# Second norm, routing, residuals and gates moved from VectorE to ScalarE, GpSimd and TensorE; key columns zeroed in three parts

**Trace summary.** One profiled execution on the slowest core, in us unless ns is written; L12 is line 12 of the kernel. 1 busy time (PEld: TensorE's weight loads), 2 busy tenths in 40 slices (PEclk: granted clock), 3 DMA queues, 4 the chain that ended last, 5 costly groups with the idle time before them and its releaser, 6 DMA issues. The chain is left out here.

```text
span 240.0 us, 5568 instructions; the slowest of 8 cores (236.7 to 240.0 us)
## 1 busy us (share of the span) xinstructions
PE 218.1 (91%) x1642; PEld 193.4 (81%) x1642; DVE 213.2 (89%) x867; ACT 163.4 (68%) x515; POOL 130.7 (54%) x259
## 2 busy tenths in 40 slices
PE   7998999899979999999997998979997898897996
PEld 6986787789758888797877886977896897896895
DVE  3589999999999999999999999999999999603684
ACT  2346887767756995877875979766744788554471
POOL 3821999954403766253973666873703686548100
PEclk9999999999999999999999999999998899999999
DMA  4792000000000000000000000000000000000000
GB/s 117 171 290 80 1 1 3 1 4 1 0 0 3 1 3 1 3 0 0 1 4 0 4 11 0 4 0 0 4 0 0 15 1 0 3 0 1 3 11 11
DMA packets 3635, 4.53 MB, mean 19 GB/s; under 512 B 643, under 2 KB 3213, under 8 KB 3606
## 3 DMA queue, kind: packets, MB, share of 16 engines
q1 hardware_dynamic: 3174, 3.87, 5.9%
q10 hardware_dynamic: 432, 0.31, 0.5%
HBM read 3.92 MB, written 0.26 MB: 17 GB/s over the span
## 5 line engine op out<-in xcount | busy, mean ns | idle before, releaser
L572 DVE MATCH_REPLACE8 WORK<-TOPV,WORK 128x48 f32<-128x48 f32 (+29 forms) x180 | 76.5, 432 | 0.0
L564 DVE MAX8 TOPV<-WORK 128x8 f32<-128x48 f32 (+29 forms) x180 | 70.8, 436 | 0.0
L1071 PE MATMUL pO<-VX,PT 128*128 128x128 f32 x320 | 46.6, 278 | 0.7
L1028 PE MATMUL pS<-KT,QB 128*128 128x128 f32 (+24 forms) x116 | 40.2, 428 | 4.7 <-ACT S L800 3.4
L1071 PEld LDWEIGHTS pO<-VX,PT 128*128 128x128 f32 x320 | 40.9, 192 | 2.0 <-ACT PT L835 1.9
L1059 PE MATMUL pT<-minus_ident,WORK 128*128 128x128 f32 x252 | 37.2, 279 | 1.4 <-ACT WORK L827 1.2
L471 POOL TENSOR_TENSOR rsum<-ORAW,minus_one 128x4 f32<-128x4 f32 x15 | 15.2, 1012 | 40.4 <-ACT ORAW L840 40.4
L491 POOL TENSOR_TENSOR fu<-fa,fc 128x128 f32<-128x128 f32 x39 | 17.9, 458 | 31.6 <-ACT fc L902 26.7
L1059 PEld LDWEIGHTS pT<-minus_ident,WORK 128*128 128x128 f32 x252 | 32.4, 193 | 3.2 <-ACT WORK L827 2.9
L835 ACT ACTIVATE PT<-pT 128x128 f32<-128x128 f32 (+3 forms) x64 | 27.9, 437 | 10.1 <-PE pT L1059 8.8
L800 ACT ACTIVATE S<-pS 128x80 f32<-128x80 f32 (+29 forms) x58 | 23.4, 404 | 12.7 <-PE pS L1029 12.7
(11 more groups left out here) (175 smaller groups left out, 452.0 us busy)
## 6 DMA issues: line engine op xcount, KB each, us to landing
w_w<-in_w SPq DMA_DIRECT2D x3, 832.0 KB
w_wmod_cols<-in_wmod_cols ACTq DMA_DIRECT2D x2, 128.0 KB, 4.0
xres<-in_x SPq DMA_DIRECT2D x4, 64.0 KB, 2.9
out<-osum SPq DMA_DIRECT2D x4, 64.0 KB, 1.5
xin<-in_x SPq DMA_DIRECT2D x1, 192.0 KB, 5.0
w_wmod_rows<-in_wmod_rows SPq DMA_DIRECT2D x1, 128.0 KB
xin<-in_x SPq DMA_DIRECT2D x1, 64.0 KB, 2.7
w_ident<-in_ident SPq DMA_DIRECT2D x1, 64.0 KB, 3.3
```

The source lines that it names most:

```text
L564: dve.max(TOPV[:, slot, k, 8 * r:8 * r + 8], src[:, slot, k, 0:n]).then_inc(s["search"], 1)
L572: dve.match_replace(out=WORK[:, slot, k, 0:n], in_to_replace=TOPV[:, slot, k, 8 * r:8 * r + 8], in_values=src[:, slot, k, 0:n], imm_value= ...
L1028: pe.matmul(bank[:, 0:wide], QB[:, j, :, :], KT[:, g, 0:wide], start=True, stop=False)
L1071: ins = pe.matmul(pO[:, VW * k:VW * k + VW], PT[:, H % 2, P * c:P * c + P], VX[:, c, k % NG, :], start=c == 0, stop=c == blocks - 1)
```

**Starting point.**

| | us |
|---|---|
| time, median of 3 runs | 241.0 (240.46 to 242.37) |
| profiled execution, slowest core's span | 240.0 |
| PE (TensorE) busy | 218.1, 91% |
| PEld (its weight loads) busy | 193.4, 81% |
| DVE (VectorE) busy | 213.2, 89% |
| ACT (ScalarE) busy | 163.4, 68% |
| POOL (GpSimd) busy | 130.7, 54% |

**Computes.**

```python
    h = _layernorm(x) * (1 + ca) + sa
    x = x + ga * attention(h)       # causal, the TOP = 32 largest scores of each row, 16 heads
    h = _layernorm(x) * (1 + cb) + sb
    x = x + gb * ffn(h)

def attention(x):
    scores = einsum('bhqd,bhkd->bhqk', q, k) / sqrt(8), causal
    vals, idx = lax.top_k(scores, 32)
    attn = softmax(scores kept at idx, -inf elsewhere)
    return (attn @ v) @ Wo.T + bo

def ffn(xf):                        # 8 experts, hidden 176, and a shared one
    scores = softmax(xf @ gate_w.T)
    _, idx = lax.top_k(scores + gate_b, 2)
    rw = zeros.at[rows, idx].add(take_along_axis(scores, idx))
    h = silu((xf @ w1 + b1) * (xf @ w3 + b3))
    return sum_e rw_e * (h @ w2 + b2) + shared_expert(xf)
```

**Modification.** For chunks 0 to 2, TensorE adds the residuals (two products with the identity), ScalarE copies the sum out and sums rows and squares, GpSimd finishes the norm and does the routing but for the maximum and its index. GpSimd also scales the first norm's later inputs and forms the gates; ScalarE takes the second pair of modulations. The final chunk keeps the work on VectorE. GpSimd's one memset of columns 128 to 511 behind step 0 becomes three of 128 columns behind steps 1, 5 and 9. The places in `CHUNK_WORK` change. The core of the diff:

```diff
-CHUNK_WORK = {(5, 2): (('project', 0),), (6, 0): (('root', 0),), (6, 3): (('norm', 0),), (7, 0): (('router', 0),), (9, 1): (('project', 1),), ...
-BESIDE = {1: ((4, 'inputs', 0),), 6: ((22, 'norm', 0),), 7: ((4, 'scale', 0), (19, 'logits', 0), (30, 'route', 0)), ...
+CHUNK_WORK = {(5, 1): (('project', 0),), (5, 2): (('lift', 0),), (5, 3): (('square', 0), ('root', 0)), (6, 1): (('norm', 0),),
+              (6, 3): (('router', 0),), (7, 1): (('pick', 0),),
+              (9, 0): (('project', 1),), (9, 1): (('lift', 1),), (9, 2): (('square', 1), ('root', 1)), (10, 0): (('norm', 1),),
+              (10, 2): (('router', 1),), (11, 0): (('pick', 1),),
+              (13, 0): (('project', 2), ('lift', 2)), (13, 2): (('square', 2), ('root', 2)), (13, 3): (('norm', 2),),
+              (14, 1): (('router', 2),), (14, 2): (('pick', 2),),
...
+BESIDE = {6: ((28, 'logits', 0),), 7: ((12, 'route', 0),), 10: ((18, 'logits', 1),), 11: ((6, 'route', 1),),
+          14: ((14, 'logits', 2), (28, 'route', 2))}
+ZEROED_BEHIND = (1, 5, 9)
...
@@ GpSimd
+            for q in range(1, NQ):
+                pool.tensor_scalar(xn1[:, q, :], xin[:, q, :], nmean1[:, q:q + 1], rstd1[:, q:q + 1], ALU.add, ALU.mult)\
+                    .then_inc(s["ln1"], 1)
...
+            def minus_mean(c):
+                pool.wait_ge(s["lifted"], c + 1)
+                pool.tensor_scalar(nmean2[:, :], sum2[:, :], -1.0 / D, 1.0, ALU.mult, ALU.mult).then_inc(s["ln2"], 1)
+            def scale_2(c):
+                pool.wait_ge(s["squared"], c + 1)
+                pool.tensor_scalar(var2[:, :], ssq2[:, :], 1.0 / D, EPS, ALU.mult, ALU.add).then_inc(s["ln2"], 1)
+                pool.wait_ge(s["ln2"], 3 * c + 2)
+                pool.tensor_tensor(rstd2[:, :], var2[:, :], minus_half[:, 0:1], ALU.pow).then_inc(s["ln2"], 1)
+                pool.wait_ge(s["ln2"], 3 * c + 3)
+                pool.tensor_scalar(xn2[:, :], x2[:, c, :], nmean2[:, :], rstd2[:, :], ALU.add, ALU.mult).then_inc(s["xn2_done"], 1)
+            def biased_scores(c):
+                pool.wait_ge(s["rexp_done"], c + 1)
...
+            def pick(c):
+                pool.wait_ge(s["top"], 2 * c + 2)
...
+                pool.tensor_tensor(rw[:, 0:E], score[:, :], rhit[:, 0, :], ALU.mult).then_inc(s["rw_done"], 1)
...
-                if st == 0:
+                if st in ZEROED_BEHIND:
+                    block = ZEROED_BEHIND.index(st) + 1
                     for buffer in (E1, WORK):
                         for h in range(DEEP):
-                            pool.memset(buffer[:, h, :, P:N], 0.0).then_inc(s["zeroed"], 1)
-                elif st == 1:
+                            pool.memset(buffer[:, h, :, P * block:P * block + P], 0.0).then_inc(s["zeroed"], 1)
+                if st == 1:
                     spread(2 * BLOCKS, 3 * BLOCKS)
+                    gate_rows()
@@ VectorE: norm_2, scale_2, routing and finish of chunks 0 to 2, other_inputs and gate_rows go; this stays for them
+            def logits_max(c):
+                dve.wait_ge(s["log_full"], c + 1)
+                dve.tensor_reduce(rneg[:, :], MID[:, 0:E], AX_X, ALU.max, negate=True).then_inc(s["rneg_done"], 1)
+            def top_two(c):
+                dve.wait_ge(s["route"], c + 1)
+                dve.max(rtop[:, :], rbias[:, :]).then_inc(s["top"], 1)
...
@@ ScalarE
+            def lift(c):
+                act.wait_ge(s["y_full"], c + 1)
+                act.activation(x2[:, c, :], MID, ACT.Copy, accum_out=sum2[:, :]).then_inc(s["lifted"], 1)
+            def square(c):
+                act.wait_ge(s["ln2"], 3 * c + 1)
+                act.activation(xn2[:, :], x2[:, c, :], ACT.Square, bias=nmean2[:, :], accum_out=ssq2[:, :]).then_inc(s["squared"], 1)
+            def finish(c):
+                act.wait_ge(s["y2_full"], c + 1)
+                act.activation(osum[:, c, :], pY[:, 0:D], ACT.Copy).then_inc(s["fin_done"], 1)
@@ TensorE
             def project_out(c):
-                pe.matmul(MID[0:w, :], OT[:, 0:w], woT_ga[:, :], start=True, stop=True).then_inc(s["y_full"], 1)
+                if c < FINAL:
+                    pe.wait_ge(s["xres_ready"], NC_)
+                    pe.matmul(MID, ident[:, :], xres[:, c, :], start=True, stop=False)
+                pe.matmul(MID, OT[:, :], woT_ga[:, :], start=c == FINAL, stop=True).then_inc(s["y_full"], 1)
             def biases(c):
-                pe.matmul(pY[0:w, 0:D], rwT[:, c % 2, 0:w], b2_gb[:, :], start=False, stop=True).then_inc(s["y2_full"], 1)
+                ins = pe.matmul(pY[:, 0:D], rwT[:, c % 2, :], b2_gb[:, :], start=False, stop=c == FINAL)
+                if c < FINAL:
+                    ins = pe.matmul(pY[:, 0:D], ident[:, :], x2[:, c, :], start=False, stop=True)
+                ins.then_inc(s["y2_full"], 1)
```

More of the change, by code:

```diff
@@ L174, in pieces @@
                 yield "slot", st
+        yield "finish", FINAL - 1
 def expert_slots():
@@ L192, in group_rows, with blocks_of @@
     return slice(QH * DH * g, QH * DH * (g + 1))
+ZEROED_BEHIND = (1, 5, 9)
+def blocks_of(st):
+    return st * STEP_QUERIES // P
 def after(eng, sem, value):
@@ L278, in build_program @@
         meanvar2 = sb("meanvar2", [P, 2])
+        nmean1 = sb("nmean1", [P, NQ])
+        sum2 = sb("sum2", [P, 1])
+        nmean2 = sb("nmean2", [P, 1])
+        ssq2 = sb("ssq2", [P, 1])
+        var2 = sb("var2", [P, 1])
+        score = sb("score", [P, E])
         rstd2 = sb("rstd2", [P, 1])
@@ L430, in _, with gate_rows @@
             root_1(1, NQ)
+            pool.tensor_scalar(nmean1[:, 1:NQ], meanvar1[:, 1:NQ, 0], -1.0, 1.0, ALU.mult, ALU.mult).then_inc(s["nmean1"], 1)
+            pool.wait_ge(s["nmean1"], 1)
+            pool.wait_ge(s["rstd1"], 2)
+            for q in range(1, NQ):
+                pool.tensor_scalar(xn1[:, q, :], xin[:, q, :], nmean1[:, q:q + 1], rstd1[:, q:q + 1], ALU.add, ALU.mult)\
+                    .then_inc(s["ln1"], 1)
+            def gate_rows():
+                pool.wait_ge(s["rows_done"], 1)
+                pool.tensor_scalar(g_sign[:, :, :], rows[:, 0:2, :], 0.0, 2.0, ALU.is_ge, ALU.mult).then_inc(s["gate_rows"], 1)
+                pool.wait_ge(s["gate_rows"], 1)
+                pool.tensor_scalar(g_sign[:, :, :], g_sign[:, :, :], -1.0, 1.0, ALU.add, ALU.mult).then_inc(s["gate_rows"], 1)
+                pool.wait_ge(s["gate_rows"], 2)
+                pool.tensor_tensor(g_size[:, :, :], rows[:, 0:2, :], g_sign[:, :, :], ALU.mult).then_inc(s["gate_rows"], 1)
+                pool.wait_ge(s["gate_rows"], 3)
+                pool.tensor_scalar(g_size[:, :, :], g_size[:, :, :], 0.25, 1.0, ALU.max, ALU.mult).then_inc(s["gate_rows"], 1)
+                pool.wait_ge(s["gate_rows"], 4)
+                pool.tensor_tensor(gates[:, :, :], g_sign[:, :, :], g_size[:, :, :], ALU.mult).then_inc(s["gates_ready"], 1)
             def spread(lo, hi):
@@ L479, in normalise, with last_root @@
                 own_outputs(pool, st).then_inc(s["norm_done"], 1)
[L481 to L484, removed]
+            def last_root():
+                pool.wait_ge(s["norm2"], 4)
+                pool.tensor_tensor(rstd2[:, :], veps2[:, :], minus_half[:, 0:1], ALU.pow).then_inc(s["rstd2"], 1)
+            def minus_mean(c):
+                pool.wait_ge(s["lifted"], c + 1)
+                pool.tensor_scalar(nmean2[:, :], sum2[:, :], -1.0 / D, 1.0, ALU.mult, ALU.mult).then_inc(s["ln2"], 1)
@@ new lines, in _ @@
+            PICKS = 6
+            def biased_scores(c):
+                pool.wait_ge(s["rexp_done"], c + 1)
+                pool.tensor_tensor(rinv[:, :], rtotal[:, :], minus_one[:, 0:1], ALU.pow).then_inc(s["pick"], 1)
+                pool.wait_ge(s["pick"], PICKS * c + 1)
+                pool.tensor_scalar(score[:, :], rexp[:, :], rinv[:, :], 1.0, ALU.mult, ALU.mult).then_inc(s["pick"], 1)
+                pool.wait_ge(s["pick"], PICKS * c + 2)
+                pool.tensor_tensor(rbias[:, :], score[:, :], col("gb"), ALU.add).then_inc(s["route"], 1)
@@ new lines, in pick @@
+            def pick(c):
+                pool.wait_ge(s["top"], 2 * c + 2)
+                pool.tensor_copy(ridf[:, :], ridx[:, 0:2]).then_inc(s["pick"], 1)
+                pool.wait_ge(s["pick"], PICKS * c + 3)
+                pool.tensor_scalar(rhit[:, 0, :], col("iota"), ridf[:, 0:1], 1.0, ALU.is_equal, ALU.mult).then_inc(s["pick"], 1)
+                pool.tensor_scalar(rhit[:, 1, :], col("iota"), ridf[:, 1:2], 1.0, ALU.is_equal, ALU.mult).then_inc(s["pick"], 1)
+                pool.wait_ge(s["pick"], PICKS * c + 5)
+                pool.tensor_tensor(rhit[:, 0, :], rhit[:, 0, :], rhit[:, 1, :], ALU.add).then_inc(s["pick"], 1)
+                pool.wait_ge(s["pick"], PICKS * c + 6)
+                after(pool, s["rwT_full"], c)
+                pool.wait_ge(s["ones"], 5)
+                pool.wait_ge(s["padded"], 3)
+                pool.tensor_tensor(rw[:, 0:E], score[:, :], rhit[:, 0, :], ALU.mult).then_inc(s["rw_done"], 1)
@@ L530, in _ @@
```

(119 more changed lines are left out.)

26 lines of the change are left out of this document (9 added, 17 removed).

**Effect.** The edit cost 3.6% of the run time.

The changed kernel is slower: 250.3 us median (248.7 to 251.9, 4 runs) against 241.7 us (240.5 to 242.6) for the kernel before, a ratio of 1.036 with a 95% interval of 1.030 to 1.042.

The account below looks back on a forecast made before the run. The prediction took VectorE to bound the kernel where the change acts: 241.0 us, less 11 us taken from VectorE, plus 3.5 us given back for waits and hops, gives 233.5 us, with a range of 229.0 to 239.0.

Parts of the forecast that it names:

- VectorE bounds the kernel where the change acts: In two search stretches VectorE is busy 39.58 of 40 and 30.00 of 30 us; TensorE has 1.5 to 2.7 free.
- About 11 us go from VectorE: Residual and norm work of the first three chunks, 8.5 us, and first-norm scalings and gates, some 2 us, leave VectorE.
- GpSimd and ScalarE have room: They can absorb the moved work: three passes a chunk on ScalarE, about 3 us a chunk on GpSimd.
- 3 to 4 us are given back for a longer wait behind the search and for hops and queues: Allowance of 3 to 4 us for TensorE's and ScalarE's backlog behind the search and new hops holding up in-order queues.
- The wait behind the search does not shrink, and may grow: VectorE's 9.6 us wait behind the search stays or grows, as TensorE must do slightly more in 11 us less.
- The way to the other side: TensorE already sets the pace, or GpSimd's and ScalarE's queues stall, holding back transposes: 243 us; chance of over 1% slower 0.06.

**Why the prediction was wrong: the places, not the moved work.**

The main cause, shown by runs: the new places at which the moved work stands in each engine's order. A place is the point of an engine's own order (so many operations of the search for VectorE, a piece of a step for the others) behind which a woven-in operation stands. The change took 8.0 us off VectorE, but VectorE stood still for 9.2 us inside the search where it had not waited before, and its wait behind the search grew from 9.6 to 15.0 us. With four groups of places moved (chunk 0's projection one piece later, the second memsets one step earlier, VectorE's router places for chunks 0 and 1 later, chunk 2's routing earlier) and nothing of the work put back, the kernel took 239.9 us (ratio to the kernel before 0.992, 0.989 to 0.994) in place of 250.3 us (1.036). So these places cost about 4.4% of the time. The same moved work, with them mended, gives 0.8% less than the kernel before (0.4% against the faster of its executions); as 5.2 us of stops for the biased scores (the router's scores with `gate_b`, whose top two VectorE takes) are left in that kernel, this is not what the moved work gives by itself.

Point by point:

- **VectorE bounds the kernel where the change acts.** Right. With VectorE's maxima over 64 columns fewer, 11.7 us less VectorE work and nothing else changed, the kernel before took 234.5 us in place of 242.3. With one block of keys left out of TensorE's product with the values, it took 241.8, no clear gain. TensorE's 91% busy share hid room: with the narrower maxima it did the same 1,642 matmuls in a span 7.6 us shorter. The Trainium skill, Perfetto Trace Analysis, section Identifying the Most-Contended Engine, says that the busy share of matmuls is no good measure of how near TensorE is to its limit. This case's runs agree, by the same 7.6 us.
- **About 11 us go from VectorE.** Mis-sized. Its busy time fell from 213.2 to 205.2 us, by 8.0 us. I had added the mean durations of fifty short records (11.6 us in full), and neighbouring records overlap: in the trace of the kernel before a maximum of the logits is listed from 68.80 for 0.16 us, and the next operation starts at 68.87. The durations of all VectorE records added up fell by 10.6 us, the time in which it was busy by 8.0. Nor does the time fall by as much as VectorE's work: 11.7 us less gave 7.8 us, as VectorE then waited some 3 us for norm and router steps.
- **GpSimd and ScalarE have room.** Right as a share, and the wrong question. GpSimd is busy 59% of the span. The added work did not slow the search either: the largest group of its maxima, 180 of them, took 436 ns each before and 437 after. But each of the three new waits of TensorE is for an operation that stands behind another in GpSimd's order, or behind a stretch of search in VectorE's: the outputs of step 3 behind 1.8 us of scaled weights (TensorE waited 2.1 us), the kept tile of step 5 (the difference of two tiles of exponentials, which TensorE transposes) behind six memsets of 2.9 us (1.5 us), the routing weights of chunk 2 behind nine more places of search and then behind the normalising of step 13 (3.8 us). GpSimd's share of the moved norm and routing was priced a little low as well, at 3 us a chunk; its twelve operations take 3.6.
- **3 to 4 us are given back for a longer wait behind the search and for hops and queues.** This is the step that failed. The trace of the changed kernel showed 14.6 us: 9.2 us of waits inside the search and 5.4 us behind it. The mechanism of those inside: VectorE takes its operations in order, so at a place that comes before its data it stops with search work ready behind it. The maximum of chunk 0's logits stood at place 28 of step 6, reached at 58.9 us; TensorE's logits came at 63.8 us. In the kernel before the residual add, the statistics and the maximum stood in VectorE's own order too, but late enough (the maximum at 68.8 us), and it waited 0.0 us there. The Trainium skill, PSUM — Partial Sum Buffer, section Engine vs sequencer instructions, says that the queues of ScalarE, VectorE and GpSimd are strict FIFO. The 4.9 us stop agrees.
- **The wait behind the search does not shrink, and may grow.** Right, and the growth was priced too low. It came from one place. TensorE stood 3.78 us for chunk 2's routing weights, and then had a granted clock of 0.50, the lower level of 1.2 GHz, from 190 to 194 us and 0.67 to 198 us. With the top two of chunk 2 nine places earlier and its weights ahead of the normalising, the kernel took 246.1 us (1.019), and the wait behind the search was 8.9 us. In the three traces with this place mended that wait was 8.8 or 8.9 us, in the three with other places mended alone 14.6 to 15.0. The 9.6 us of the kernel before are those of its two slowest cores; on the other six it was 8.3.
- **The way to the other side.** I had named one: GpSimd's and ScalarE's queues stall at the new norm and router places and hold back the transposes, all 11 us turn into a longer wait behind the search, 243 us. In part it happened. Queues did stall at the new places, and TensorE waited for GpSimd; but the larger stops were VectorE's own, inside the search, and the longer wait behind it came from chunk 2's routing weights and not from a transpose. Its time was low by 7 us, as I let the 11 us vanish but did not let stalls cost more than had been freed, and gave no price to the clock.

Moving the places one by one gave, as ratios to the kernel before: chunk 0's projection 1.023, VectorE's places of chunks 0 and 1 1.020, chunk 2's routing 1.019, the second memsets 1.031 (not told apart from the unmended 1.036), chunks 0 to 2 together 1.007, all 0.992. The four gains add up to about 5% of the time, where all together gave 4.4%. A wait that is taken away in one place partly comes back at the next: with the places of chunks 0 to 2 mended, VectorE stood 4.1 us at chunk 1's biased scores, and with all four groups moved still 3.0.

**What to carry to other kernels.**

When work leaves the pacing engine but its results are still used there, list the places in that engine's order where it will now meet another engine's data, and estimate from the trace when each arrives against when the place is reached. A place that is 5 us early stops the pacing engine for 5 us, more than the 2.8 us of work that I had counted for a whole chunk there. What comes back of it when the place is mended is less, as the next place may be reached too early in turn: later places for stops of 9.2 us gave 1.6% of the time, some 4 us. To see what an engine will save, count from the start of a record to the start of the next in its timeline; a sum of mean durations of short records gives too much, here 11.6 us for 8.0. And when a move makes a kernel slower, move its places before giving up the move: here the same work went from 1.036 to 0.992.

**What the runs showed of the hardware.**

- A single wait of TensorE was followed by a stretch at half clock: 3.78 us of waiting, then a granted clock of 0.50 over 4 us and 0.67 over the next 4, in which 37 matmul records ran where 38 ran in one window of 4 us at 1.00. Behind this wait the clock fell on all eight cores. Behind shorter ones it is not the same from core to core: a wait of 1.50 us at 64 to 67 us, alike on all eight cores of one execution, was followed by a lower clock on three of them, and one of 2.2 us at 49 to 51 us on four of eight in one run, three of eight in another and none in the changed kernel. The Trainium skill, TensorE: Matmul & The Clock Gate, section What's actually happening, says that the throttled 1.2 GHz is the default and activity releases it. The rows agree: 0.50, the 1.2 GHz level, behind the 3.78 us of standing, and 1.00 again after 37 matmul records.
- GpSimd's price for what VectorE had done depends on the form: the scaling of 128x128 took 443 ns against 347, a two-input operation on 128x256 took 731 against 426, and the comparison with zero (and a product with a constant) of 128x256 took 1,097 against 290, 3.8 times. The first number is GpSimd's each time. The Trainium skill, GPSIMD Engine Reference, section Engine selection, gives about twice VectorE's time for two inputs and about the same for one. The two-input operation with 1.7 agrees roughly, while the one-input comparison does not, and the measurement decides.
- A sum along each row that ScalarE takes beside its pass (its accumulator) comes with a second record of 192 to 204 ns beside the pass of 268 to 393 ns.
